# Cross-attention kernel: scores of a chunk's first group issued one chunk earlier, keys and values loaded apart

**Profiler page.** How to read it: one execution, slowest core, us unless ns; L and a number is a source line. 1 busy time by engine, 2 the same in 40 slices (tenths; PEclk the granted TensorE clock), 3 DMA queues, 4 the chain that set the end, 5 groups by cost and what they waited for, 6 DMA issues and landing times. The chain is left out here.

```text
span 759.4 us, 16918 instructions
## 1 busy us (share of the span) xinstructions
PE 590.0 (78%) x5236; PEld 373.7 (49%) x5256; DVE 469.8 (62%) x765; ACT 388.9 (51%) x924; POOL 294.7 (39%) x325
## 2 busy tenths in 40 slices
PE   3588826687688688677636978999998759999995
PEld 1455513343344344222225755555557638888884
DVE  5167775587688688400076777777773446666665
ACT  1255514475577477567711125656562236666662
POOL 4557629100000000000004464444443138888882
PEclk9599967798999899899976998999999779999998
DMA  5563208340442243123230000000000045556540
GB/s 118 127 181 89 84 27 201 116 117 25 116 130 70 73 127 118 28 61 85 64 69 1 0 1 1 1 1 1 2 1 1 1 165 186 171 175 185 165 134 28
DMA packets 50139, 61.70 MB, mean 81 GB/s; under 512 B 15696, under 2 KB 43930, under 8 KB 50090
## 3 DMA queue, kind: packets, MB, share of 16 engines
q1 hardware_dynamic: 47658, 57.56, 25.9%
q0 software_dynamic: 1952, 2.74, 1.7%
q10 hardware_dynamic: 480, 0.79, 0.4%
HBM read 54.04 MB, written 6.93 MB: 80 GB/s over the span
## 5 line engine op out<-in xcount | busy, mean ns | idle before, releaser
L281 DVE TENSOR_REDUCE mx<-ps 128x8 f32<-128x1008 f32 x160 | 186.3, 1205 | 74.8 <-PE ps L264 74.8
L1028 ACT ACTIVATE probs<-ps 126x512 f32<-126x512 f32 x320 | 171.7, 595 | 104.5 <-PE ps L945 100.2
L957 PE MATMUL ps<-probs,v_two 126*18 126x256 f32 x1152 | 94.4, 401 | 23.4 <-ACT probs L1028 23.3
L1737 POOL TENSOR_TENSOR scaled<-silu,c_rows 128x512 f32<-128x512 f32 x64 | 82.8, 1296 | 35.4 <-DMA c_rows<-expert_weight_scratch 18.0
L945 PE MATMUL ps<-q_all,k_two 64*126 64x256 bf16 x576 | 64.3, 309 | 38.0 <-DMA v_two<-v_scratch 22.1
L1402 POOL TENSOR_TENSOR pn<-pw,recips 128x1024 f32<-128x1024 f32 x32 | 60.6, 1894 | 64.5 <-DVE recips L1431 64.5
L1377 ACT ACTIVATE pw<-ps,neg_m 128x256 f32<-128x256 f32 x128 | 59.0, 473 | 48.5 <-DVE neg_m L1417 48.5
L251 POOL DMA_DIRECT2D q_all<-neg_p x12 | 6.5, 549 | 188.2 <-DVE neg_p L311 188.2
L945 PEld LDWEIGHTS ps<-q_all,k_two 64*126 64x126 bf16 x576 | 29.2, 138 | 85.1 <-ACT probs L1028 47.3
L1700 ACT ACTIVATE silu<-ps 128x512 f32<-128x512 f32 x64 | 38.3, 599 | 51.1 <-PE ps L1464 46.8
L1756 DVE TENSOR_TENSOR ps<-scaled,ps 128x512 f32<-128x512 f32 x64 | 44.6, 696 | 31.1 <-POOL scaled L1737 31.1
(11 more groups left out here) (236 smaller groups left out, 1107.0 us busy)
## 6 DMA issues: line engine op xcount, KB each, us to landing
c_rows<-expert_weight_scratch SPq DMA_DIRECT2D x32, 512.0 KB, 3.9
k_two<-k_scratch SPq DMA_DIRECT2D x36, 252.0 KB
k_one<-k_scratch SPq DMA_DIRECT2D x27, 252.0 KB, 2.7
v_two<-v_scratch SPq DMA_DIRECT2D x36, 141.8 KB
w_raw<-in_W_up SPq DMA_DIRECT2D x32, 128.0 KB, 3.0
k_scratch<-k_out SPq DMA_DIRECT2D x10, 252.0 KB, 2.1
w_raw<-in_W_down SPq DMA_DIRECT2D x32, 64.0 KB, 3.2
v_scratch<-vv SPq DMA_DIRECT2D x11, 141.8 KB
```

The costliest lines, as they stand in the source:

```text
L281: nc.vector.tensor_reduce(mx[:, s, :, 2 * g:2 * g + 2, :].rearrange("p a n t -> p a (n t)"), ps[:, b:b + 2, 0:4 * KC].rearrange("p b (n k) ...
L957: last = nc.tensor.matmul(ps[32 * j:32 * j + VW, AC, QB * (g % 2):QB * (g % 2) + QB], v_tile(slice(v, v + VW)), probs[:, g % 2, j, :], sta ...
L1028: nc.scalar.activation(probs[:, g % 2, 2 * b:2 * b + 2, :].rearrange("k h q -> k (h q)"), ps[0:KC, s2_bank(stage, g, b), :], ACT.Exp).then ...
L1737: nc.gpsimd.tensor_tensor(scaled[:, n, :], silu[:, n, :], c_rows[:, s, 512 * n:512 * n + 512], ALU.mult).then_inc(scaled_ready, 1)
```

**Timings so far.**

| what | value |
|---|---|
| median of three executions | 763.9 us (762.66 to 764.37) |
| the profiled execution's own time | 761.24 us |
| its span in the trace | 759.4 us |
| PE (matmul) busy | 590.0 us, 78% |
| DVE busy | 469.8 us, 62% |
| ACT busy | 388.9 us, 51% |
| mean granted TensorE clock | 0.914 of full speed |
| ACT exponentials L1028 | 320 in 171.7 us; 104.5 us idle before them |
| DVE maxima L281 | 160 in 186.3 us; 74.8 us idle before them |

**Reference program.**

```python
def _L0_xattn_ref(query, key, value, mask, Wq, bq, Wk, bk, Wv, bv, Wo, bo):
    B, S, D, H = (2, 256, 128, 16)
    DK = D // H
    ...
    q = _proj(query, Wq, bq)
    k = _proj(key, Wk, bk)
    v = _proj(value, Wv, bv)
    scores = jnp.einsum('bhqd,bhkd->bhqk', q, k) / np.sqrt(DK)
    m = mask[:, None, :, :]
    scores = jnp.where(m == 0, jnp.float32(-1000000000.0), scores)
    p = jax.nn.softmax(scores, axis=-1)
    x = jnp.einsum('bhqk,bhkd->bhqd', p, v)
    x = x.transpose(0, 2, 1, 3).reshape(query.shape[0], -1, D)
    return jnp.einsum('bsd,ed->bse', x, Wo) + bo
...
x = x + jnp.tanh(g_xattn[0]) * _L0_xattn_ref(_layernorm(x, axis=-1), ctx_1024, ctx_1024, mask_Bx1xS2_ik0, ...)
x = x + jnp.tanh(g_ffn[0]) * _L0_ffn_ref(_layernorm(x, axis=-1), ...)
```

**Modification.**

`scores_two` of group g + 1 is now issued ahead of the values of group g throughout, across the border of two chunks too: in the turn of a chunk's last group, the first group of the next chunk's scores is issued, from the other half of `k_two`. The scores of a stage's first chunk's first group are issued ahead of the loop, and the last chunk's second group ahead of the transposes of the maxima. Keys and values have semaphores of their own. SyncE loads a stage's first keys ahead of the store of the maxima's rows, and in the loop the chunk's values first, then the keys of the first pass, then the next chunk's keys of the second pass.

```diff
--- before.py
+++ after.py
@@ -238,7 +238,7 @@
             max_rows_in = [sem(f"max_rows_in{half}") for half in range(2)]
             stage_sems = []
             for stage in range(NB + 1):
-                names = ["k_one_in0", "k_one_in1", "kv_two_in0", "kv_two_in1", "s1_ready", "s1_free", "mx_ready",
+                names = ["k_one_in0", "k_one_in1", "k_two_in0", "k_two_in1", "v_two_in0", "v_two_in1", "s1_ready", "s1_free", "mx_ready",
                          "s2_ready", "s2_free", "p_free"]
                 stage_sems.append({n: nc.alloc_semaphore(name=f"{n}_st{stage}") for n in names})
             S1, S2, AC = 0, 4, 7
@@ -843,26 +843,35 @@
                         sp.dma_start(dst, v_dram[bass.ds(c, 1)].rearrange("c k n -> (c k) n")).then_inc(z, 16)
+                    def load_first(stage):
+                        if stage > 1:
+                            sp.wait_ge(stage_sems[stage - 1]["s2_ready"], m * 8 + 2)
+                            sp.sem_inc(sp_passed, 1)
+                        load_k(k_two[:, 0, :, :], 0, stage_sems[stage]["k_two_in0"])
+                    load_first(1)
                     for stage in range(1, NB + 1):
                         z = stage_sems[stage]
-                        one, two = stage < NB, stage > 0
+                        one = stage < NB
                         def body(c, s):
+                            sp.wait_ge(z["p_free"], c * 4 + P_START - 4)
+                            sp.sem_inc(sp_passed, 1)
+                            load_v(v_two[:, s, :], c, z[f"v_two_in{s}"])
                             if one:
                                 sp.wait_ge(z["s1_free"], c * 4 + S1_START)
                                 sp.sem_inc(sp_passed, 1)
                                 load_k(k_one[:, s, :, :], c + 1, z[f"k_one_in{s}"])
-                            if two:
-                                sp.wait_ge(z["p_free"], c * 4 + P_START - 4)
-                                sp.sem_inc(sp_passed, 1)
-                                load_k(k_two[:, s, :, :], c, z[f"kv_two_in{s}"])
-                                load_v(v_two[:, s, :], c, z[f"kv_two_in{s}"])
+                            sp.wait_ge(z["p_free"], c * 4 + P_START - 1)
+                            sp.sem_inc(sp_passed, 1)
+                            load_k(k_two[:, 1 - s, :, :], c + 1, z[f"k_two_in{1 - s}"])
                         each_chunk(sp, m, body)
                         if one:
+                            load_first(stage + 1)
                             sp.wait_ge(max_rows_ready, stage + 1)
                             store_maxima(sp, stage, 0)
                     for s in range(EB):
@@ -932,13 +941,13 @@
                     pe.wait_ge(zeros_ready, 1)
                     for stage in range(1, NB + 1):
                         z = stage_sems[stage]
-                        one, two = stage < NB, stage > 0
+                        one = stage < NB
                         q2 = QB * (stage - 1)
-                        def scores_two(c, k_tile, g):
-                            pe.wait_ge(z["s2_free"], c * 8 + (2 * g + (1 if stage < NB else 0) + 1))
+                        def scores_two(c, k_tile, g, ahead=0):
+                            pe.wait_ge(z["s2_free"], c * 8 + (2 * g + 8 * ahead + (1 if stage < NB else 0) + 1))
                             for jj in range(2):
                                 for b in range(2):
                                     r = slice(ROWS * b, ROWS * b + ROWS)
@@ -966,14 +975,14 @@
                         def last_k(r, pair):
                             return k_last[r, pair, :]
-                        if two:
-                            if stage > 1:
-                                pe.wait_ge(oacc_saved, stage - 1)
-                            nc.tensor.matmul(ps[:, AC, :], zeros[:, 0:P], zeros[:, :], start=True, stop=True)
-                            for half in range(2):
-                                pe.wait_ge(max_rows_in[half], 48 * stage)
+                        if stage > 1:
+                            pe.wait_ge(oacc_saved, stage - 1)
+                        nc.tensor.matmul(ps[:, AC, :], zeros[:, 0:P], zeros[:, :], start=True, stop=True)
+                        pe.wait_ge(z["k_two_in0"], 16)
+                        for half in range(2):
+                            pe.wait_ge(max_rows_in[half], 48 * stage)
+                        scores_two(0, lambda r, pair: k_two[r, 0, pair, :], 0)
                         def body(c, s):
                             def k1(r, pair):
@@ -982,32 +991,38 @@
                             def k2(r, pair):
                                 return k_two[r, s, pair, :]
+                            def next_k(r, pair):
+                                return k_two[r, 1 - s, pair, :]
                             def v2(cols):
                                 return v_two[:, s, cols]
-                            if two:
-                                pe.wait_ge(z[f"kv_two_in{s}"], (c - s) * 16 + 32)
                             for g in range(NG):
-                                scores_two(c, k2, g)
+                                if g + 1 < NG:
+                                    scores_two(c, k2, g + 1)
+                                else:
+                                    pe.wait_ge(z[f"k_two_in{1 - s}"], (c + s) * 8 + 16)
+                                    scores_two(c, next_k, 0, 1)
                                 if one:
                                     if g == 0:
                                         pe.wait_ge(z[f"k_one_in{s}"], (c - s) * 8 + 16)
                                     scores_one(pe, c + 1, k1, g, stage)
-                                if g:
-                                    values(c, v2, g - 1)
-                            values(c, v2, NG - 1)
+                                if g == 0:
+                                    pe.wait_ge(z[f"v_two_in{s}"], (c - s) * 8 + 16)
+                                values(c, v2, g)
                         each_chunk(pe, m, body)
+                        scores_two(m, last_k, 1)
                         if one:
                             transpose_maxima(pe, stage, n)
-                        for g in range(NG + 1):
-                            if g < NG:
-                                scores_two(m, last_k, g)
-                                if stage + 1 < NB:
-                                    scores_one(pe, 0, first, g, stage + 1)
-                            if g:
-                                values(m, lambda cols: v_last[:, cols], g - 1)
+                        for g in range(NG):
+                            if 1 <= g < NG - 1:
+                                scores_two(m, last_k, g + 1)
+                            if stage + 1 < NB:
+                                scores_one(pe, 0, first, g, stage + 1)
+                            values(m, lambda cols: v_last[:, cols], g)
                 @block.scalar
                 def _(act):
```

**Outcome.** Run time went down by 4.5%.

The changed kernel took 727.33 us (median of four executions, 726.3 to 727.42) against 763.28 us for the kernel before beside it. The ratio is 0.9551, with a 95% interval of 0.9523 to 0.9579: 36 us or 4.5% faster.

The account below looks back on a forecast made before the run. VectorE was to bound chunks of stages 1 to 3 and ScalarE's exponentials those of stage 4. Gains of 12 + 10 + 3 + 3 = 28 us, less 1 us, gave 737 us, 728 to 747 us in 8 of 10 cases.

Parts of the forecast that it names:

- A chunk of stages 1 to 3: Stages 1 to 3: a chunk takes VectorE's 5.1 us against 5.56 us, about 0.57 us over some 21 borders, 12 us.
- Stage 4: Stage 4, without reductions: a chunk falls to the exponentials' 4.23 us, nine gaps of about 1.2 us less 0.1 us, 10 us.
- The borders of stages: Last chunks: about 1 us in each of three stages; starts of stages 2 and 3: 1.5 us each; 3 + 3 us.
- The stall in stage 1 swallows what is won ahead of it: Stage 1: the 8.93 us stall waits for loads and swallows what is won ahead of it; given nothing.
- A loss of 1 us for the extra key load and for colder matmuls: All stages: 1 us taken off the gain for one extra key load a stage and colder matmuls.
- The rival of the forecast: Borders of chunks: next keys land late, 36 waits of about 0.8 us beyond the saving, 790 us; slower given 0.03.
- the chunk terms: Borders of chunks: 12 us gained in stages 1 to 3 and 10 us in stage 4.

**Why the forecast had the right mechanism and was 9 us short.**

The main cause of the measured 36 us is the order in which TensorE issues its instructions, at the border of two chunks above all. Before, the next chunk's first scores stood behind the last values, the last values waited for the last exponentials, and ScalarE then sat idle for 1.07 or 1.31 us until new scores came. With the new order and the old kind of loads the kernel took 735.11 us against 763.15 us (ratio 0.9633); with the new loads and the old order 757.93 us (0.9942). The changed kernel has both and took 727.33 us (0.9551). So the order alone brought 28 us, the loads alone 5 us, and some 3 us need both. The change also moved each group's first-pass scores behind the next group's second-pass scores, and scores at the borders of stages; these parts of the new order were not tried apart.

The Trainium skill ("TensorE: Matmul & The Clock Gate", Step-by-step: what each phase is for) says that matmuls stay in program order and that only weight loads are pulled ahead. The traces agree: with the new loads and the old order, the next keys were loaded a chunk earlier, the next scores still came behind the last values, and the gap of 1.08 us stayed.

**A chunk of stages 1 to 3, forecast at 5.1 us: right.** The forecast named VectorE as the new limit, with 4.92 us of work and some turn-round. Measured in stage 3 are 4.88 and 5.36 us in turn, 5.12 us on average, against 5.68 us. That VectorE sets it was shown by halving what it reads: the changed kernel fell to 4.59 us a chunk and 718.46 us, while the same edit in the kernel before left its chunks 5.57 us apart. The Trainium skill ("VectorE: DVE Perf Modes", The perf-mode tier table) says that a reduction runs in the basic mode only. Nothing here shows the modes; a reduction of half the elements took 0.68 us instead of 1.14 us, so it pays for the size, though not in full proportion. Forecast were 12 us for the three stages, 0.57 us at each of 21 borders; the trace shows 4.7 + 5.3 + 4.6 = 14.6 us. Of these, 11.2 us lie in the 19 steps from one chunk's reductions to the next that are free of the first chunks and the stall, 0.59 us each, so the step was sized well. The other 3.4 us lie in the stages' first chunks and around the stall of stage 1. The count was low by its own rule: three times nine borders less the two in front of the stall are 25, which gives 14 us.

**Stage 4, forecast at 10 us: right, with a little luck.** It shrank from 55.50 to 45.13 us, 10.4 us; ScalarE's exponentials run almost without a break, 4.39 us a chunk against 5.43 us on average (335.82 to 368.39 us, six chunks). That is 1.04 us at each of nine borders, 9.4 us, where 1.1 us were set. The first chunk helped, which was not forecast: before, it took 6.44 us (323.82 to 330.26) at a granted clock of 0.73; after, the exponentials run through it without a gap.

**The borders of stages, forecast at 6 us: too small.** This is the main term that was mis-sized. The three borders gave 2.7 + 3.7 + 2.7 = 9.1 us. Forecast were 1 us for a group of exponentials moved ahead at each of three last chunks, and 1.5 us of the wait for values at each of two starts. From the last running maximum of a stage's loop to ScalarE's copy of the stage's sums, the last chunks gave 0.8, 1.3 and 2.4 us, 4.5 instead of 3 us; in the kernel before and the same with half the reductions this part differs by up to 0.9 us, so the single figures are rough. From that copy to the next stage's first exponential, the starts gave 1.9, 2.4 and 0.3 us, 4.6 instead of 3 us: stage 2 now begins 1.43 us and stage 3 1.42 us behind the copy (before 3.35 and 3.79 us). Of the whole wait for values, 3.0 and 3.2 us of TensorE's time, the forecast had counted half. With the new loads alone it was 1.66 and 1.62 us, with the new order alone 1.62 and 2.46 us, so either brings most of that second part.

**The stall in stage 1 swallows what is won ahead of it: half right.** No gain was given to the start of stage 1. It came 2.6 us earlier; 0.6 us of that were already there at the last running maximum in front of it (109.97 instead of 110.52 us), and TensorE's wait for the first loads fell from 8.27 us (8.44 us in the kernel before with half the reductions) to 6.25 us. That the first scores now wait for keys alone does not explain it: with the new order alone they waited for keys and values together, and that wait was 6.59 us. What all the kernels with the shorter wait share is that these loads are asked for ahead of the first-pass keys; this was not tried by itself. The stall itself was as long as before in sum, 2.99 + 5.75 us against 8.93 us, but two more groups were done by its end, and that end came earlier (137.21 instead of 138.91 us). TensorE waited there for values before and for keys of both passes after, while GpSimd was loading constants and the DMA engines were 0.87 to 0.90 busy from the stage's start to the stall's end; that those loads are the cause was not tried.

**A loss of 1 us for the extra key load and for colder matmuls: no such loss at the starts, but the opposite.** Before, the first chunk of every stage ran partly at the lower of TensorE's two levels (1.2 of 2.4 GHz): the granted clock over it was 0.64, 0.76, 0.64 and 0.73. In stage 3 ScalarE took 7.58 us for it (258.34 to 265.92). The windows of the kernel before, over the first chunk of stage 3 and over the work just behind stage 4:

```profile
258.00:266.00 8.00, 7.42 (x92) 3.76 (x88) 5.02 (x5) 4.42 (x9) 0.00 (x0) 0.64 0.10 35
...
379.00:391.00 12.00, 7.72 (x48) 5.36 (x40) 7.03 (x20) 0.59 (x1) 0.00 (x0) 0.86 0.00 0
```

The same of the changed kernel:

```profile
239.00:246.00 7.00, 5.74 (x100) 3.00 (x104) 4.75 (x5) 5.59 (x11) 0.00 (x0) 1.00 0.49 150
...
343.00:357.00 14.00, 9.94 (x40) 7.43 (x40) 7.31 (x21) 0.50 (x2) 0.00 (x0) 0.63 0.00 0
```

The granted clock (third column from the end) is 0.64 before and 1.00 after in the first chunk of stage 3, and from VectorE's first reductions there to those of the next chunk it now takes 4.97 us (241.44 to 246.41) instead of 7.38 us (258.77 to 266.15). What lifted the clock is open. A start that comes sooner is not enough: with the new loads alone stage 3 began 1.62 us behind the copy, and its first chunk still had 0.76; in the changed kernel with half the reductions stage 4 began 1.42 us behind the copy, as in the changed kernel, and its first chunk had 0.54 and not 1.00. The clock was not varied by itself, so its share of the gain at the starts is read from the traces and not isolated.

Behind stage 4 it is the other way in this pair of traces: 0.86 before, 0.63 after, and the sixteen matmuls of the output projection took 3.73 us instead of 2.02 us. The rest of the span grew by 1.7 us, but the same instructions scatter by 2.1 us among the six kernels, and two other kernels with the new order had 0.86 and 0.73 there; so this is not shown to be a cost of the change.

**The rival of the forecast, keys that land late at each border: did not come.** It set 36 waits of about 0.8 us for the next chunk's keys (29 us, which makes 793 and not 790 us). In the changed kernel TensorE waited for these keys twice in all, 6.2 us ahead of stage 1 and 2.9 us in that stage's stall. Inside the loops of stages 2 to 4 no gap of ScalarE at a border of chunks is longer than 0.87 us, and in stages 2 and 3 these gaps follow VectorE's pace.

The forecast was a gain of 27 us. In sum, the chunk terms came to 25 us where 22 us were forecast; the borders of stages and the start of stage 1 came to 11.7 us where 6 us were forecast; the part behind the stages was 1.7 us longer, where 1 us of loss was set. The step that fell short is thus the pricing of the stages' borders and first chunks, not the mechanism.

**What to carry to other kernels.**

When an engine idles once per turn of a loop, look at what its feeder has queued in front of the work it waits for: moving that work one place ahead, across the borders of chunks and stages, was worth 28 of 36 us here, with the same instructions. Before sizing such a change, find which engine is next in line (VectorE with 4.9 us a chunk, ScalarE with 4.5 us) and forecast its time, not the gap. Split a semaphore that covers two loads when the first use needs only one of them: together with earlier loads this was worth the other 8 us here, and the whole wait that it removes counts (the split and the earlier loads were not tried apart).

**What was not expected of the hardware.**

The granted clock over a stage's first chunk differs between kernels with the same short wait in front of it. In the changed kernel it was 1.00 in stages 2 to 4. With the new loads alone it was 0.76, 0.76 and 0.55 there, and in the changed kernel with half the reductions 1.00, 1.00 and 0.54. With the new order but the old loads, TensorE waited 2.32 us for values at the start of stage 4, and the clock was 0.65 from 299 to 308 us; stage 4 took 50.1 us there against 45.1 us. No run here tells what decides it.

Leaving the loop over chunks costs TensorE 4.1 to 4.2 us in stages 1 and 3 (before 3.5 and 3.3 us), with nothing in the profile that it waits for, and almost nothing in stage 2 (the transposed maxima reached VectorE 0.51 us after its last running maximum). In both kernels the profile lists at least one packet of instructions (about 0.02 MB, on a DMA queue of their own) inside each of these long idle stretches, and none where TensorE leaves stage 2's loop. With the new order but the old loads it is the same, and near the end of stage 2 such a packet comes only after TensorE has gone on (232.6 to 233.0 us). A wait for code would fit this, but which engine the packets are for is not shown, and no run here tried it.

With the new loads and the old order, which has a wait added at the end of every chunk's turn, ScalarE's gap at the turn of the loop grew from 1.31 to 1.54 us, while the gap inside a pair of chunks stayed at 1.08 us; the wait was not tried by itself.
